# Local attention scores of two heads issued alternately on the two row halves, feed-forward products in other banks, new orders on every engine

**Profiler page.** How to read it: one execution, slowest core, us unless ns; L and a number is a source line. 1 busy time by engine, 2 the same in 40 slices (tenths; PEclk the granted TensorE clock), 3 DMA queues, 4 the chain that set the end, 5 groups by cost and what they waited for, 6 DMA issues and landing times.

```text
span 4240.9 us, 143942 instructions
## 1 busy us (share of the span) xinstructions
PE 3920.6 (92%) x51008; PEld 3164.1 (75%) x51008; DVE 3437.1 (81%) x5289; ACT 2941.3 (69%) x7610; POOL 2726.8 (64%) x3451
## 2 busy tenths in 40 slices
PE   5999799995999999999999999999999999999996
PEld 5888688884777777777777777777777777777775
DVE  7999544445989888898898988989889898898984
ACT  5888577774777767777676776767767777677774
POOL 3333223225877777777777777777777777777772
PEclk9999899997999999999999999999999999999998
DMA  2000000000121111211112111121111211111111
GB/s 81 0 0 0 5 0 0 0 0 23 37 56 34 34 39 31 56 33 31 39 33 53 34 30 39 31 56 32 32 39 31 56 33 31 39 31 37 34 30 44
DMA packets 128483, 131.86 MB, mean 31 GB/s; under 512 B 72001, under 2 KB 81474, under 8 KB 127170
## 3 DMA queue, kind: packets, MB, share of 16 engines
q1 hardware_dynamic: 128066, 126.27, 12.4%
HBM read 23.46 MB, written 2.10 MB: 6 GB/s over the span
## 4 chain that ended last, share of the span: by engine, by line
PE 56%; issue 14%; POOL 12%; DVE 10%; ACT 5%; SPq 1%; POOLq 1%; DMA 1%; DVEq 0%; ACTq 0%
PE bank L1651 6%; PE bank L1699 6%; PE bank L1427 5%; PE bank L1688 5%; PE bank L1429 4%; PE bank L1428 4%; PE bank L1672 4%; PE bank L1496 3%; POOL rsb L627 3%; PE bank L1474 3%; PE bank L1748 3%; DVE n2c L1236 2%; PE bank L1508 2%; DVE rs L1257 2%; PE bank L1534 2%
## 5 line engine op out<-in xcount | busy, mean ns | idle before, releaser
L596 POOL TENSOR_TENSOR rsb<-tu 128x512 f32<-128x512 f32 x768 | 993.1, 1303 | 411.5 <-PE bank L1651 400.7
L1222 DVE TENSOR_TENSOR tu<-bank,tabs 128x1024 f32<-128x1024 f32 x768 | 933.7, 1216 | 231.9 <-POOL rsb L596 101.1
L558 POOL TENSOR_TENSOR P<-P,ri 128x512 f32<-128x512 f32 x256 | 266.6, 1041 | 589.5 <-DVE ri L1129 589.5
L1651 PE MATMUL bank<-ident,rsb 128*128 128x128 f32 x3072 | 497.4, 285 | 116.7 <-POOL rsb L627 105.0
L627 POOL TENSOR_TENSOR rsb<-rsb,rn 128x512 f32<-128x512 f32 x576 | 594.7, 1047 | 1.8 <-issue 1.6
L1427 PE MATMUL bank<-W_high,yTh 128*128 128x512 f32 x1152 | 556.0, 483 | 29.3 <-DVE gT L1322 18.7
L919 ACT ACTIVATE P<-bank,nb,rn 128x64 f32<-128x64 f32 x1536 | 497.3, 413 | 68.9 <-POOL nb L618 60.9
L1651 PEld LDWEIGHTS bank<-ident,rsb 128*128 128x128 f32 x3072 | 343.3, 142 | 195.0 <-issue 104.4
L1428 PE MATMUL bank<-W_low,yTh 128*128 128x512 f32 x1152 | 464.2, 403 | 0.0
L1429 PE MATMUL bank<-W_high,yTl 128*128 128x512 f32 x1152 | 463.7, 402 | 0.0
L1672 PEld LDWEIGHTS bank<-KT,QP 64*32 64x32 f32 x24576 | 362.9, 107 | 87.9 <-issue 87.9
(11 more groups left out here) (138 smaller groups left out, 9024.4 us busy)
## 6 DMA issues: line engine op xcount, KB each, us to landing
QP<-PTs SPq DMA_DIRECT2D x672, 64.0 KB, 2.0
V<-PTs SPq DMA_DIRECT2D x672, 64.0 KB, 2.0
W<-attn_w_dram SPq DMA_DIRECT2D x5, 1536.0 KB, 6.8
xs<-XB SPq DMA_DIRECT2D x48, 128.0 KB
xs<-XB SPq DMA_DIRECT2D x48, 127.0 KB
W<-attn_w_dram SPq DMA_DIRECT2D x5, 512.0 KB, 3.8
F<-up_w_dram SPq DMA_DIRECT2D x6, 384.0 KB, 7.1
XA<-x_dram SPq DMA_DIRECT2D x4, 512.0 KB, 6.2
```

What stands on the lines that cost most here:

```text
L596: pool.tensor_tensor(r, t[:, 0], t[:, 1, :, ::-1, :], ALU.add).then_inc(C.rsum.sem, 1)
L1222: dve.tensor_tensor(t, ps, tb, ALU.mult).then_inc(C.rotated.sem, 1)
L1651: t = pe.transpose(TRPS[i % 2][:, j * T:(j + 1) * T], rsb[:, o:o + 128], ident[:, :])
```

**Old kernel.**

| what | before |
|---|---|
| median of 3 runs, us | 4231.08 |
| profiled execution, its own time, us | 4242.73 |
| profiled execution, span, us | 4240.9 |
| mean granted clock of TensorE (1 is full) | 0.971 |
| TensorE busy, us (share of the span) | 3920.6 (92%) |
| TensorE weight loads, busy, us | 3164.1 (75%) |
| VectorE busy, us | 3437.1 (81%) |
| ScalarE busy, us | 2941.3 (69%) |
| GpSimd busy, us | 2726.8 (64%) |
| chain that ended last: TensorE, issue, GpSimd, VectorE, ScalarE | 56%, 14%, 12%, 10%, 5% |
| local score matmuls, busy, us (records) | 425.5 (24576) |

**Computes.**

```python
def local_attention(q, k, v):            # windows of 32 queries
    ...
    bk2, bv2 = (look(bk), look(bv))      # each window sees itself and the one before
    ...
    sim = jnp.einsum('bhwie,bhwje->bhwij', bq, bk2) * QK_SCALE
    sim = jnp.where(mask, -jnp.finfo(sim.dtype).max, sim)
    attn = jax.nn.softmax(sim, -1)
    out = jnp.einsum('bhwij,bhwje->bhwie', attn, bv2)
...
def ffn_layer(x, g, bln, W1, b1, W2, b2):
    ...                                  # xn: layer norm of x
    hg = xn @ W1 + b1
    a, gate = jnp.split(hg, 2, -1)
    return a * jax.nn.gelu(gate, approximate=False) @ W2 + b2
...
for i in range(DEPTH):                   # DEPTH = 6
    x = attn_layer(shift_tokens(x), Wqkv[i], q_scale[i], k_scale[i], Wo[i]) + x
    x = ffn_layer(shift_tokens(x), ln_g[i], ln_b[i], W1[i], b1[i], W2[i], b2[i]) + x
```

**Patch.** The two score steps of a unit become one. It waits until the row maxima, sums and exponentials of both halves of the unit before are done, issues both mask products, and then the small products of the two halves in turn, one for each row half, into the two score banks; its counter rises by two at the end. The three gate products move from the score banks to a projection bank, a transpose bank and the bank of the input transposes, the three linear products to the other projection bank, a transpose bank and the first projection bank; the waits of these products are now passed in by the list of steps. All five engines' lists of steps and the order of the DMA steps are new.

```diff
-        GATES = [SPS[0], SPS[1], YPS]
-        LINEARS = [PROJ[0], PROJ[1], TRP]
+        GATES = [PROJ[0], TRP, YPS]
+        LINEARS = [PROJ[1], PTP, PROJ[0]]
...
-                def scores(w, r, freed=None):
+                def scores(w, *freed):
...
-                    pe.wait_ge(C.below.sem, C.below.before(n, r + 1))
-                    pe.wait_ge(C.prob.sem, C.prob.before(n, r + 1))
-                    bank, half = SPS[r], slice(64 * r, 64 * (r + 1))
-                    pe.matmul(bank[:, :].rearrange("t (c k) -> t c k", c=8), identb[:, :],
-                              masks[:, T:T + 2 * WIN].unsqueeze(1).to_broadcast([128, 8, 2 * WIN]),
-                              start=True, stop=False)
+                    pe.wait_ge(C.below.sem, C.below.before(n, 2))
+                    pe.wait_ge(C.prob.sem, C.prob.before(n, 2))
+                    for r in range(2):
+                        pe.matmul(SPS[r][:, :].rearrange("t (c k) -> t c k", c=8), identb[:, :],
+                                  masks[:, T:T + 2 * WIN].unsqueeze(1).to_broadcast([128, 8, 2 * WIN]),
+                                  start=True, stop=False)
                     for c in range(8):
                         for b in range(T // WIN):
                             first = 0 if b else WIN
-                            q = QT[p][half, c * T + b * WIN:c * T + (b + 1) * WIN]
                             k0 = (p * 8 + c) * T
-                            k = KT[half, k0 + b * WIN - WIN + first:k0 + (b + 1) * WIN]
-                            mm = pe.matmul(bank[b * WIN:(b + 1) * WIN, c * 2 * WIN + first:(c + 1) * 2 * WIN], q, k,
-                                           start=False, stop=c == 7)
-                    mm.then_inc(C.scores.sem, 1)
+                            for r in range(2):
+                                half = slice(64 * r, 64 * (r + 1))
+                                q = QT[p][half, c * T + b * WIN:c * T + (b + 1) * WIN]
+                                k = KT[half, k0 + b * WIN - WIN + first:k0 + (b + 1) * WIN]
+                                mm = pe.matmul(SPS[r][b * WIN:(b + 1) * WIN, c * 2 * WIN + first:(c + 1) * 2 * WIN], q, k,
+                                               start=False, stop=c == 7)
+                    mm.then_inc(C.scores.sem, 2)
...
+                    t.block(up_gate, -3, 0, t.held_by(CL.v_sb, 0, 1), t.filled_by(CF.gate, -4, 3))
+                    t.block(up_linear, -3, 0, t.held_by(CL.v_sb, 0, 2), t.filled_by(CF.gate, -4, 1))
+                    t.block(up_gate, -3, 1, t.held_by(CL.qk_sb, 0, 3), t.filled_by(CF.gelu, -4, 2))
+                    t.block(up_linear, -3, 1, t.held_by(CL.qk_sb, 0, 4), t.filled_by(CF.upd, -4, 1))
+                    t.block(up_gate, -3, 2, t.held_by(CL.yT_low, 2, 1), t.filled_by(CF.xnT, -3, 1))
+                    t.block(up_linear, -3, 2, t.filled_by(CF.gelu, -3, 1))
+                    t.unit(scores, 0)
+                    t.unit(project, 2, 0, t.used_by(CF.gate, -3, 3, 0))
```

More of the change, by code:

```diff
@@ L487, in turns @@
             def turns(t):
+                t.unit(spread, -4)
                 t.block(shift_state, -2)
@@ L491, in turns @@
                 t.unit(spread, -1)
-                t.unit(spread, 0)
                 t.refill(load_wo)
@@ L669, in turns @@
                 def turns(t):
+                    t.unit(rotate_sum, -2, 2)
+                    t.unit(normalise, -4)
+                    t.unit(rotate_sum, -2, 3)
+                    t.unit(newton, -2)
+                    t.unit(unit_length, -2, 1)
+                    t.unit(bias, -3, 0)
+                    t.unit(bias, -3, 1)
+                    t.unit(unit_length, -2, 2)
+                    t.unit(unit_length, -2, 3)
                     t.refill(split_low, 0)
+                    t.refill(split_low, 1)
                     t.unit(stage, 0)
+                    t.unit(rotate_sum, -1, 0)
                     t.unit(rotate_sum, -1, 1)
-                    t.refill(split_low, 1)
+                    t.refill(split_low, 2)
+                    t.unit(normalise, -3)
+                    t.refill(split_low, 3)
                     t.unit(rotate_sum, -1, 2)
-                    t.refill(split_low, 2)
                     t.unit(rotate_sum, -1, 3)
-                    t.refill(split_low, 3)
-                    t.unit(normalise, -3)
+                    t.unit(stage, 1)
                     t.unit(newton, -1)
@@ L681, in turns @@
                     t.unit(unit_length, -1, 1)
+                    t.unit(bias, -2, 1)
                     t.unit(unit_length, -1, 2)
-                    t.block(split_xnT, -3)
                     t.unit(rotate_sum, 0, 0)
-                    t.unit(bias, -2, 1)
                     t.unit(unit_length, -1, 3)
-                    t.unit(stage, 1)
                     t.unit(rotate_sum, 0, 1)
+                    t.unit(normalise, -2)
                     t.unit(rotate_sum, 0, 2)
@@ L691, in turns @@
                     t.refill(split_low, 4)
+                    t.unit(newton, 0)
                     t.refill(split_low, 5)
-                    t.unit(normalise, -2)
-                    t.block(make_rstd, -2)
-                    t.unit(newton, 0)
                     t.unit(bias, -1, 0)
+                    t.unit(bias, -1, 1)
                     t.unit(unit_length, 0, 1)
+                    t.unit(rotate_sum, 1, 0)
                     t.unit(unit_length, 0, 2)
-                    t.unit(rotate_sum, 1, 0)
-                    t.unit(bias, -1, 1)
-                    t.unit(unit_length, 0, 3)
                     t.unit(stage, 2)
                     t.unit(rotate_sum, 1, 1)
+                    t.block(split_xnT, -3)
+                    t.unit(unit_length, 0, 3)
+                    t.unit(normalise, -1)
                     t.unit(rotate_sum, 1, 2)
+                    t.block(make_rstd, -2)
                     t.unit(rotate_sum, 1, 3)
-                    t.unit(normalise, -1)
                     t.unit(newton, 1)
+                    t.unit(unit_length, 1, 1)
                     t.unit(bias, 0, 0)
-                    t.unit(unit_length, 1, 1)
+                    t.unit(stage, 3)
+                    t.unit(bias, 0, 1)
                     t.unit(unit_length, 1, 2)
                     t.unit(rotate_sum, 2, 0)
-                    t.unit(bias, 0, 1)
                     t.unit(unit_length, 1, 3)
-                    t.unit(stage, 3)
                     t.unit(rotate_sum, 2, 1)
[L716 to L725, removed]
                 all_layers(pool, turns)
@@ L972, in turns @@
                 def turns(t):
+                    t.unit(root, -2)
+                    t.unit(square, -1, 0)
                     t.refill(split_high, 0)
+                    t.unit(square, -1, 1)
+                    t.unit(exps_heads, -3, 0)
                     t.refill(split_high, 1)
+                    t.unit(exps_heads, -3, 1)
+                    t.unit(square, -1, 2)
+                    t.unit(exps_rest, -3)
                     t.refill(split_high, 2)
+                    t.unit(store_trans, -2, 1)
+                    t.unit(store_o, -4, 0)
                     t.unit(square, -1, 3)
+                    t.unit(store_trans, -2, 2)
                     t.refill(split_high, 3)
-                    t.unit(exps_rest, -3)
-                    t.unit(store_o, -4, 0)
-                    t.unit(store_trans, -2, 2)
+                    t.block(store_xnT, -3)
+                    t.unit(store_o, -4, 1)
                     t.unit(store_trans, -2, 3)
+                    t.unit(store_v, -2, 0)
                     t.unit(evac_x, 0)
-                    t.unit(store_v, -2, 0)
+                    t.unit(root, -1)
                     t.unit(store_v, -2, 1)
-                    t.unit(root, -1)
-                    t.unit(store_o, -4, 1)
+                    t.unit(store_trans, -1, 0)
                     t.unit(square, 0, 0)
@@ L989, in turns @@
                     t.unit(exps_heads, -2, 0)
-                    t.unit(store_trans, -1, 0)
+                    t.unit(exps_heads, -2, 1)
                     t.unit(square, 0, 2)
+                    t.unit(exps_rest, -2)
                     t.unit(store_trans, -1, 1)
-                    t.unit(exps_heads, -2, 1)
+                    t.unit(store_o, -3, 0)
                     t.unit(square, 0, 3)
-                    t.unit(exps_rest, -2)
-                    t.block(gelu, -3, 0)
-                    t.unit(store_o, -3, 0)
                     t.unit(store_trans, -1, 2)
+                    t.unit(store_o, -3, 1)
                     t.unit(store_trans, -1, 3)
-                    t.unit(evac_x, 1)
                     t.unit(store_v, -1, 0)
                     t.refill(split_high, 4)
+                    t.unit(evac_x, 1)
+                    t.unit(root, 0)
                     t.unit(store_v, -1, 1)
+                    t.unit(store_trans, 0, 0)
                     t.refill(split_high, 5)
+                    t.unit(square, 1, 0)
```

(148 more changed lines are left out.)

128 lines of the change are left out of this document (43 added, 85 removed).

**Outcome.** Run time went down by 0.76%.

The changed kernel takes 4198.95 us (median of 4 runs, 4195.4 to 4202.52), the kernel before 4230.76 us in the same session: a ratio of 0.9924 with a 95% interval of 0.9907 to 0.9941, 32 us faster. The forecast was 4,107 us, 124 us faster.

A forecast was written before the change was run, and what follows sets the result against it. The prediction took TensorE to bound the layers stage, VectorE next. From 4,231 us it took 144 us for overlapping score halves and added 20 us for longer waits: 4,107 us, range 4,045 to 4,195.

The forecast's parts named there:

- TensorE sets the pace in the layers: Layers stage, about 1,072 to 4,220 us: TensorE busy 2,981 of 3,148 us, 94.7%; VectorE follows with 87.2%.
- The score step gets 0.75 us a unit cheaper, 144 us in all: Score products: alternating row halves work at once, saving 0.75 of a possible 1.03 us a unit, 192 units, 144 us.
- The new orders give back 20 us: TensorE's idle time in the layers grows through VectorE's load, the later first row maximum and clumped feed-forward products: 20 us.
- The gate products in one clump hold their banks: Feed-forward products come in one clump whose banks the next projections need; part of the 20 us given back.
- Slower, if the halves did not overlap: Scores: issuing at 16 ns a record limits, first row maximum comes 1 us later; 64 us slower, 4,295 us; chance slower 0.14.

**Why the forecast had the direction and missed the size.**

The change made the kernel 32 us faster (4230.8 to 4199.0 us) because the small score products of the two row halves, issued alternately in one joined step, go through TensorE faster: with the halves issued in turn and all else as changed, the kernel took 4231.5 us, 1.0012 (0.9998 to 1.0025) of before. It gained a quarter of the 124 us forecast because two waits of TensorE that the kernel before hardly had gave back 73 us: taking away the reloading of its loop's code brought 4157.0 us, and moving one DMA issue besides brought 4126.1 us.

**TensorE sets the pace in the layers.** This was right as a first reading, but too strong. A loop pass of four units took 65.5 us before, with TensorE busy for 62.9 at a mean granted clock of 0.97; at a clock of 1.00, in layer 1, it was busy for 61.7 and the pass still took 65.1 us, so the work of TensorE alone did not set the time. With the code kept loaded the changed kernel's pass takes 61.4 us at a clock of 1.00, with TensorE busy for 58.9 and VectorE for 56.4: at the same clock 2.8 us less work, 0.7 us a unit, and 3.7 us less time.

**The score step gets 0.75 us a unit cheaper, 144 us in all.** The size held: the score products fell from 418.9 to 290.8 us, 128 us, and the mask products, which the forecast left out, from 148.0 to 113.8 us; TensorE's work in the layers fell by 133 us in all. The reason held by half. The prediction took the four column tiles of one row half as full, and the other row half as idle; a full overlap would have halved the 2.06 us that the two halves took. It reckoned 14 ns a record for full tiles from records of 64 columns, but a quarter of the score records (6,048 of 24,192) move only 32 columns, which makes some 12 ns, an estimate by the same sum; the measured 16 ns was less close to full than it seemed. In the joined step, still one half behind the other, the two halves took 1.81 us. Alternating then made 1.40 us: 10.9 ns a record instead of 14.1. So alternation is worth 0.41 us a unit, 79 us in 192 units, of which 29 us reached the end with the code kept loaded. Whether the products themselves overlap, or the weight loads of one half and the products of the other, the runs do not show.

The Trainium skill, "TensorEngine Tiling (Array Packing)", section "Theoretical Speedup", gives up to two times for a small dimension of 64 or less. The measured factor here, 1.81/1.40 = 1.29, stays within that.

**The new orders give back 20 us.** This is the step that failed: 20 us for longer waits on VectorE and GpSimd. TensorE's idle time in the layers grew by 86 us, although its wait for GpSimd ahead of the transposes shrank from 104 to 19 us. Two waits that no term of the prediction named are the largest:

1. *Code loading at the loop's head.* The changed lists moved TensorE's loop in the code, and in layers 2 to 6 it no longer stayed loaded: 381 instruction packets instead of 266, and a median closing branch of 2.67 us instead of 0.23. In one such pass TensorE then stood 3.3 us ahead of the down products. After this stall these took 4.47 us instead of 2.94, and the mean granted clock of the pass was 0.97; in a pass without the stall it was 1.00, the level of 2.4 GHz throughout. Placing the loop's first instruction at the start of a block of code, and nothing else, gave 42 us.
2. *A DMA queue in order.* The queue reached the load of the output weights, which waits for the last output product of the layer before, ahead of the scatter that TensorE needs next. That product had moved into the next group of the new order. Issuing the load behind the scatter gave 31 us more.

With the reloading in the loop and the held scatter removed the kernel took 4126 us: 19 us above the forecast, within its range of 4,045 to 4,195. That it comes so near is partly luck. In the layers TensorE's work was then 161 us below that of the kernel before, not 144, and its idle time 42 us above, not 20. Some of this idle time is still code loading: with the loop placed, ten stalls of 3.1 to 4.5 us, 38 us together, remained at the jumps into the loops and from one layer to the next; no run removed them.

The kernel before, with its loop placed so that its code was loaded anew on every pass, lost only 10 us (4239.4 against 4229.1 us). There a pass ends with sixteen output products, and in one pass they ran for 1.95 us while a branch of 1.71 us waited for its code, so that TensorE did not stand still. The changed pass ends with the short score products, which in one pass ended 0.2 us after the branch began, and begins with the down products, for which VectorE then waited 5.8 us, against 1.6 us without the stall. That this order makes the stall dear is read from those rows; no run changed the end of the pass alone, and the branches were also shorter in the kernel before, 1.4 to 2.0 us against 2.6 to 3.3.

The Trainium skill, "Runtime: NRT & Kernel Launch", section "Instruction fetch mechanics", says that a taken branch whose target is not in the current two-page window waits until the target page is fetched. The trace agrees on the wait: branches of 2.6 to 3.3 us with 381 instruction packets in the kernel, about 0.23 us with 242. It differs on the two pages, of 256 instructions each there: the placed loop jumped back over 1,940 records and still took 0.23 us, and the measurement decides.

**The gate products in one clump hold their banks.** The prediction named this. The projections' wait for them grew from 19 to 44 us, more than the whole 20 us of that term.

**Slower, if the halves did not overlap.** They did go faster when alternated, so issuing at 16 ns a record was not the limit, but the danger lay near. Without the alternation, the changed kernel came out at before's time; and the joined alternating step in the old order took 4323.5 us: VectorE, whose order asks for the row maxima early, waited 228 us for the scores instead of 12, the largest new wait there. The step pays only with the orders and banks that were changed with it. How much of this the banks carry, and how much the orders, was not tried.

**What to carry to other kernels.**

Before a change to a long loop's list of steps is priced, look whether the loop stays loaded: the count of instruction packets and the time of its closing branch show it, and the place at which the loop begins can turn it over. Look also at what the engine still has to run when the branch is reached: long products there hid a load of 1.7 us, short ones hid 0.2 us. After the change, compare idle time group by group; a wait called "issue" at a loop's head, and a DMA queue that stands behind one late semaphore, are two that no count of work foresees. A cheaper step helps only if the engine that consumes its result asks for it at the new time.

**What the runs showed of the hardware.**

A TensorE loop of 1,940 records a pass ran without loading code again when it began at the start of a block of code: the branch took about 0.23 us, and the kernel 242 instruction packets. Where it did not stay loaded, the prefetch hint at its head did not hide the loading: the branch still took 2.6 to 3.3 us. Fetching anew did not have this price in every order: with 410 packets the kernel before lost 10 us, and in one of its passes output products issued ahead of the branch ran for 1.95 us while it waited 1.71 us.

Small float32 products of 64 rows by 32 columns, with a weight load for each record, took 14.1 ns a record on one row half after the other, and 10.9 ns when the two halves alternated.
